# The last step's normalised activations are turned on TensorE, and two additions move from GpSimd to VectorE

### Which function is being tuned?

```python
x = x + layernorm(attention(layernorm(x), Wq, bq, Wk, bk, Wv, bv, Wo, bo))
x = x + layernorm(ffn(layernorm(x), fast_b, w_fc, w_proj, u, v, gate))

def ffn(x, fast_b, w_fc, w_proj, u, v, gate):
    h = bitlinear(x, w_fc) + gate * (x @ v.T @ fast_b.T @ u.T)   # 512 -> 2048, rank 16
    r = maximum(h, 0)
    return bitlinear(r * r, w_proj)                              # 2048 -> 512
```

### What does the change do?

For the last step alone, PE turns each tile of `yb` in four fp32 blocks of 128x128 into a PSUM bank that held attention scores. ACT and DVE read the bank in place of the buffer that the transfer filled. The turns have places of their own in the order, one after each of two pieces of the step before's `ff_out`. The addition of the first residual of the last step (two tiles) and that of the second residual of the last tile go from POOL to DVE. The fp32 identity gets a buffer of its own instead of a part of `yb`, and the output of the step before waits until its tile of `yb` has been turned.

```diff
+LAST_TURN = {33: 0, 37: 1}
...
-        idh = idh.bitcast(F16)
+        idh, idf = idh.bitcast(F16), W["idf"][:]
...
+        def x2_last(part, i):
+
+            return x2T[:, part, :, i * P:(i + 1) * P]
+
+        def last_block(i):
+
+            return Sb[i][:, :].rearrange("p (k n) -> p k n", k=KD)
...
                     for t, p, i in due(it, B_NORM, s, 4, -1):
-                        x2_in(t, i)
+                        if t < NSTEP - 1:
+                            x2_in(t, i)
...
+            def turn_last(t, i):
+
+                pe.wait_ge(M["b_xn"], t * TILES + i + 1)
+                pe.wait_ge(M["S_done"], NSTEP * SLOTS)
+                for k in range(KD):
+                    mm = pe.transpose(Sb[i][:, k * P:(k + 1) * P], yb[:, i, k * P:(k + 1) * P], idf)
+                mm.then_inc(M["x2_block"], 1)
...
+                    for t, p, i in due(it, LAST_TURN, s, 0, -1):
+                        if t == NSTEP - 1:
+                            turn_last(t, i)
...
             def b_hi(t, i):
 
-                act.wait_ge(M[f"x2_in{i}"], (t + 1) * 16)
                 need(act, M["F_full1"], t * NF - 1)
-                act.activation(x2_blocks(0, i), landed(i), ACT.Copy).then_inc(M["b_xh"], 1)
+                if t < NSTEP - 1:
+                    act.wait_ge(M[f"x2_in{i}"], (t + 1) * 16)
+                    act.activation(x2_blocks(0, i), landed(i), ACT.Copy).then_inc(M["b_xh"], 1)
+                else:
+                    act.wait_ge(M["x2_block"], i + 1)
+                    act.activation(x2_last(0, i), last_block(i), ACT.Copy).then_inc(M["b_xh"], 1)
...
                 v.tensor_scalar(yb[:, i], yb[:, i], lnmv[:, 1, 0:1], lnrs[:, 1, 0:1], ALU.subtract,
                                 ALU.mult).then_inc(M["y_n"], 1)
+                if t == NSTEP - 1:
+                    x = x1[:, t % 2, i, :]
+                    v.wait_ge(M["y_n"], n + 1)
+                    v.wait_ge(M[f"xr_in{i}"], (t + 1) * 16)
+                    v.tensor_tensor(x, yb[:, i], x, ALU.add).then_inc(M["x1_done"], 1)
...
+                else:
+                    v.tensor_tensor(x2_last(1, i), last_block(i), x2_last(0, i), ALU.subtract).then_inc(M["b_xl"], 1)
...
                 need(v, M[f"stored{i}"], t * 16)
+                if t == NSTEP - 2:
+                    v.wait_ge(M["x2_block"], i + 1)
                 v.tensor_tensor(yc[:, i, :], Fb[i][:, :], W["s2"][:], ALU.mult).then_inc(M[f"F_free{i}"], 1)
...
+                if n == NSTEP * TILES - 1:
+                    v.wait_ge(M["c_n"], n + 1)
+                    v.tensor_tensor(yc[:, i, :], yc[:, i, :], x1[:, (NSTEP - 1) % 2, i, :], ALU.add).then_inc(M["c_out"], 1)
...
                     for t, p, i in due(it, B_NORM, s, 1, -1):
-                        b_turn(t, i)
+                        if t < NSTEP - 1:
+                            b_turn(t, i)
...
             def first_residual(t, p, i):
                 n = t * TILES + i
+                if t == NSTEP - 1:
+                    return
...
             def second_residual(t, p, i):
                 n = t * TILES + i
+                if n == NSTEP * TILES - 1:
+                    return
...
+            "idf": sb("idf", [P, P], F32),
```

More of the change, by code:

```diff
@@ L274, in steps @@
         vp, vsq = vp.rearrange("p (k c) -> p k c", k=KD), vsq.rearrange("p (k c) -> p k c", k=KD)
-        (v_in, idf, idh, fbT, fb6, bqk, gate, red, redA, bnd, p2, inv, vss, pow_in, pow_ex, pow_out, g23, usq, s1, s2,
+        (v_in, idh, fbT, fb6, bqk, gate, red, redA, bnd, p2, inv, vss, pow_in, pow_ex, pow_out, g23, usq, s1, s2,
          h1, h2, fac, s2c, sW) = carve(
-            yb[:].rearrange("p i d -> p (i d)"), (D, P, P // 2, RANK, LR, 2 * KD, 1, 9, 9, 9, 9, 9, 2, 2, 2, 2, 2, KH, KH,
+            yb[:].rearrange("p i d -> p (i d)"), (D, P // 2, RANK, LR, 2 * KD, 1, 9, 9, 9, 9, 9, 2, 2, 2, 2, 2, KH, KH,
                                                   KD, 2 * KH, 2 * KD, KH, KD, 4))
         v_in, fbT, fb6 = v_in[0:RANK], fbT[0:RANK], fb6[0:RANK]
-        idh = idh.bitcast(F16)
+        idh, idf = idh.bitcast(F16), W["idf"][:]
         bqk = bqk.rearrange("p (w c) -> p w c", w=2)
@@ L302, in steps @@
             dve_step fac_done pool_step fb6_done vp_full pow_in_done pow_done s2_ready s2_full s2_done u_ready u_block u_back
-            xn_in0 xn_in1 xn_in2 xt_in a_nat x_block a_st a_mv a_ve a_rs stat_out stat_in a_sub a_xn a_xh a_xl
+            xn_in0 xn_in1 xn_in2 xt_in a_nat x_block x2_block a_st a_mv a_ve a_rs stat_out stat_in a_sub a_xn a_xh a_xl
             A_full Q_free V_free qk_hi_done qk_lo_done qk_out0 qk_out1 qk_out2 qk_out3 stacked0 stacked1 stacked2 stacked3
@@ L480, in body @@
                     for t, p, i in due(it, B_NORM, s, 4, -1):
-                        x2_in(t, i)
+                        if t < NSTEP - 1:
+                            x2_in(t, i)
                     for t, p, i in due(it, B_NORM, s, 2, -1):
-                        x2_out(t, i)
+                        if t < NSTEP - 1:
+                            x2_out(t, i)
                     for t, p, _ in due(it, XT_SLOT, s, 0, 3):
@@ L992, in body @@
                     for t, p, i in due(it, B_NORM, s, 6, -1):
-                        b_hi(t, i)
+                        if t < NSTEP - 1:
+                            b_hi(t, i)
+                    for t, p, i in due(it, LAST_TURN, s, 1, -1):
+                        if t == NSTEP - 1:
+                            b_hi(t, i)
                     for t, p, (hg, w) in due(it, QK_SLOT, s, 1, 2, QK_EARLY, 1):
@@ L1305, in b_lo @@
                 v.wait_ge(M["b_xh"], t * TILES + i + 1)
-                v.tensor_tensor(x2_blocks(1, i), landed(i), x2_blocks(0, i), ALU.subtract).then_inc(M["b_xl"], 1)
+                if t < NSTEP - 1:
+                    v.tensor_tensor(x2_blocks(1, i), landed(i), x2_blocks(0, i), ALU.subtract).then_inc(M["b_xl"], 1)
+                else:
+                    v.tensor_tensor(x2_last(1, i), last_block(i), x2_last(0, i), ALU.subtract).then_inc(M["b_xl"], 1)
             def z_rest(t):
@@ L1355, in body @@
                     for t, p, i in due(it, B_NORM, s, 7, -1):
-                        b_lo(t, i)
+                        if t < NSTEP - 1:
+                            b_lo(t, i)
+                    for t, p, i in due(it, LAST_TURN, s, 2, -1):
+                        if t == NSTEP - 1:
+                            b_lo(t, i)
                     for t, p, (i, half) in due(it, WO_SLOT, s, 1, -1):
```

### What did one profiled run look like?

The page is one execution under the profiler, slowest core; times in us unless marked ns, Lnnn a source line. Parts: engine busy times, 40 slices in busy tenths (PEclk is TensorE's granted clock), DMA queues, the critical chain, the costliest instruction groups (busy, mean ns, idle before and its releaser), DMA issues.

```text
span 2264.3 us, 61031 instructions
## 1 busy us (share of the span) xinstructions
PE 2185.5 (97%) x20149; PEld 1656.4 (73%) x20149; DVE 1729.6 (76%) x4617; ACT 1640.1 (72%) x4629; POOL 1457.2 (64%) x2554
## 2 busy tenths in 40 slices
PE   6689999999999999999999999999999999999997
PEld 4557777787777777777777877777777777777664
DVE  8786778877788777877778777788777787776764
ACT  6677776777777776777767777777777777677752
POOL 2456666776666676666667766667766667675553
PEclk9799999999999999999999999999999999999999
DMA  7323333323333323332332233332233233322211
GB/s 252 110 89 92 89 97 102 94 74 95 109 89 95 93 79 97 96 105 83 95 102 79 91 103 89 100 94 85 85 99 108 84 100 90 90 79 74 61 39 38
DMA packets 230587, 210.79 MB, mean 93 GB/s; under 512 B 34929, under 2 KB 170097, under 8 KB 229249
## 3 DMA queue, kind: packets, MB, share of 16 engines
q1 hardware_dynamic: 227584, 198.51, 29.7%
q10 hardware_dynamic: 2688, 8.39, 1.1%
HBM read 137.53 MB, written 67.17 MB: 90 GB/s over the span
## 4 chain that ended last, share of the span: by engine, by line
PE 90%; DVE 3%; ACT 2%; issue 2%; DMA 1%; SPq 1%; POOL 1%; POOLq 0%; DVEq 0%; ACTq 0%
PE Ab L649 21%; PE F L719 19%; PE F L746 18%; PE Cb L649 9%; PE Ob L639 7%; PE Tb L619 6%; PE S L603 6%; PE F L731 3%; DMA qk_hop<-qkp 1%; DVE Sm L1199 1%; SPq L466 1%; ACT Sm L878 0%; ACT PT L896 0%; DVE r L1325 0%; DVE yb L1041 0%
## 5 line engine op out<-in xcount | busy, mean ns | idle before, releaser
L896 ACT ACTIVATE PT<-Tb 128x384 f32<-128x384 f32 x896 | 439.7, 491 | 440.1 <-PE Tb L619 436.1
L1199 DVE CUSTOM_DVE_ANT_0 Sm<-S,mask,scales 128x384 f32<-128x384 f32 (+2 forms) x1024 | 572.1, 561 | 219.4 <-PE S L603 213.4
L878 ACT ACTIVATE Sm<-Sm,nmax 128x384 f32<-128x384 f32 (+2 forms) x1024 | 584.5, 571 | 97.8 <-DVE nmax L1199 96.5
L719 PE MATMUL F<-x2T,t 128*128 128x256 f16 x4096 | 489.0, 272 | 0.0
L746 PE MATMUL F<-t,r 128*128 128x512 f16 x2048 | 482.6, 379 | 1.3 <-DVE r L1325 1.2
L719 PEld LDWEIGHTS F<-x2T,t 128*128 128x128 f16 x4096 | 397.9, 98 | 52.2
L649 PE MATMUL Ab<-xT,w_attn 128*128 128x256 f16 x2928 | 365.2, 275 | 2.0 <-DVE w_attn L1053 2.0
L746 PEld LDWEIGHTS F<-t,r 128*128 128x128 f16 x2048 | 197.1, 97 | 197.6 <-DVE r L1325 1.7
L603 PE MATMUL S<-QK 96*128 96x384 f16 (+2 forms) x1280 | 317.2, 280 | 8.5 <-DVE nmax L1199 4.1
L1440 POOL TENSOR_TENSOR lnrs<-lnve,nhalf 128x1 f32<-128x1 f32 x192 | 122.6, 639 | 310.3 <-DVE lnve L1287 128.0
L649 PEld LDWEIGHTS Ab<-xT,w_attn 128*128 128x128 f16 x2928 | 281.8, 98 | 52.2 <-issue 12.3
(11 more groups left out here) (206 smaller groups left out, 3264.1 us busy)
## 6 DMA issues: line engine op xcount, KB each, us to landing
QK<-qk_hop SPq DMA_DIRECT2D x768, 64.0 KB, 2.0
qk_hop<-qkp SPq DMA_DIRECT2D x128, 256.0 KB, 2.2
x<-in_x SPq DMA_DIRECT2D x64, 256.0 KB, 2.9
x_hop<-sq SPq DMA_DIRECT2D x256, 64.0 KB, 1.8
r<-x_hop SPq DMA_DIRECT2D x64, 256.0 KB, 2.7
out<-yb SPq DMA_DIRECT2D x64, 256.0 KB, 2.2
xa<-in_x SPq DMA_DIRECT2D x30, 512.0 KB, 3.7
xa<-in_xt SPq DMA_DIRECT2D x30, 512.0 KB, 4.5
```

The source lines that it names most:

```text
L719: pe.matmul(Fb[b][:, half * STEP:(half + 1) * STEP], W["t1"][:, mc, k, :], x2T[:, part, k, :], start=(half == 0 and k == 0 and part == 0), ...
L878: act.activation(blk, blk, ACT.Exp, bias=nmax[:, hg % 2, j % 8:j % 8 + 1], scale=-1.0, accum_out=sums[:, hg % 2, j % 8:j % 8 + 1]).then_in ...
L896: act.activation(PT[:, tile % NPT].rearrange("p b n -> p (b n)"), Tb[:, 0:WIN], ACT.Exp, bias=1.0, scale=c_score).then_inc(M["T_exp"], 1)
L1199: v.tensor_tensor_reduce(Sm[:, j % NSM, c0:WIN], Sb[j % 2][:, c0:WIN], W["mask"][:, c0:WIN], W["c"][:, 3:4], 3e38, ALU.add, ALU.min, nmax[ ...
```

### How long did it take before?

| what | value |
|---|---|
| time, median of 3 runs (lowest to highest) | 2268.48 us (2265.76 to 2268.63) |
| the profiled execution's own time | 2266.16 us |
| its span in the profile | 2264.3 us |
| PE busy, share of the span | 2185.5 us, 97% |
| DVE busy | 1729.6 us, 76% |
| ACT busy | 1640.1 us, 72% |
| POOL busy | 1457.2 us, 64% |
| PE busy in 2217.8 to 2222.9 us of the span | 0.00 of 5.10 us |
| granted TensorE clock in 2204.0 to 2217.8 us | 1.00 |
| granted TensorE clock in 2222.9 to 2243.5 us | 0.92 |

### What did the forecast say?

PE was taken to bound the kernel, also in its last 70 us. The terms 5.1 + 2.0 - 1.5 + 0.5 + 0.6 = 6.7 us gave about 2261.8 us; predicted was 2261.5 us, range 2258.5 to 2265.5 us.

### Did it help?

The kernel needs nearly the same time, 0.27% less.

| | before | after |
|---|---|---|
| time, median of 9 runs each (lowest to highest) | 2265.45 us (2262.73 to 2268.63) | 2259.27 us (2257.47 to 2261.22) |
| ratio after to before, 95% interval | | 0.9973 (0.9964 to 0.9981) |
| the profiled execution's own time | 2266.16 us | 2257.47 us |
| its span | 2264.3 us | 2255.7 us |
| PE busy | 2185.5 us | 2182.2 us |

The kernel became faster by 0.27%; the interval is 4.3 to 8.2 us of 2265.45. Of the kernel before, four more rows are needed: the start of the last-but-one step's second product, PE's second wait, the start of the last step's first product, and DVE's last evacuation of PE's result.

What follows compares the result with a forecast made beforehand.

Steps and rivals of the forecast that it cites:

- the main mechanism: Last step: the change takes the DRAM trip and DVE's turn off the path to PE's low-rank product; wait of 5.1 us goes.
- The wait for the turned rows goes: Ahead of the last step's low-rank product: PE no longer waits for the remainder of the turned rows, 5.1 us gained.
- The clock stays up behind it: Low-rank product and the eight matmuls after it: 1.31 us, not 2.52, and 1.75, not 2.57; 2.0 us gained.
- Eight turns on PE: Eight fp32 turns added on PE: at most 2.8 us at 345 ns each, overlapping, counted as 1.5 us cost.
- PE's wait for the last activations of the second product: Ahead of the turns: with POOL less in the way, PE's awaited pair comes up to 1 us sooner, 0.5 counted.
- The last addition: At the end: one addition of 1.26 us on POOL becomes about 0.69 us on DVE, 0.6 us gained.
- way to the other side: Second product: late normalised tiles make the turns hold it up, wait moves, clock falls; about 2268 us; no chance of its own.
- the remainder arrive just in time: Second tile, last step: eight matmuls take 1.75 us, rounding and remainder together 1.32 us, so the remainder should be there in time.

### Why was the prediction right?

The main cause of the measured gain is that PE, ahead of the low-rank product that reads them first, no longer waits for the last step's turned rows to come back from DRAM, 5.1 us by the trace, and that without this standstill its clock stays at 2.4 GHz, 1.7 us more. With the turn on PE alone, and the additions left on POOL, the kernel took 2259.59 us, which can't be told from the whole change's 2259.27. With the additions moved alone it took 0.9994 of the time before (0.9984 to 1.0004).

The forecast was 2261.5 us, in a range from 2258.5 to 2265.5. Its terms add up to 6.7 us off the 2268.48 us of the first three runs, which gives 2261.8; the last 0.3 us down to 2261.5 has no term. Measured were 2259.27 us, and over nine runs the kernel before took 2265.45 us, so the gain is 6.2 us by the medians. The direction and the main mechanism held. The forecast time lies 2.2 us above the measured one, as the time that it started from was 3.0 us above the nine runs' median. That the gain of 6.7 us came so near is in part luck: the terms missed in both directions. The terms, one by one, in time from the start of one group of matmuls to the start of the next:

- **The wait for the turned rows goes, forecast 5.1 us.** The trace confirms it: no wait is left. From start to start it was about 5.3 us, as the modelled end of the 32 matmuls ahead of it (7.08 us) lies some 0.16 us behind what they take from start to start at full clock.
- **The clock stays up behind it, forecast 2.0 us.** The mechanism is right, the size too large. The low-rank product and the eight matmuls behind it together took 4.72 us before and 3.05 after: 1.67 us. The forecast had set the two groups' durations of 2.52 and 2.57 us, each of which runs past the start of the next group (by 0.21 and 0.16 us), against a bare rate per column. With the trip kept and the wait filled with 22 matmuls whose result nobody reads, the two took 3.07 us at a granted clock of 1.00, which rules out fresh operands and transfers. The Trainium skill, "TensorE: Matmul & The Clock Gate", Part 1, says that the gate gives either half or full rate, by how busy PE was. The traces here agree: 0.50 over the first group behind the wait with the additions alone, 1.00 over both groups with the wait filled.
- **Eight turns on PE, forecast 1.5 us as a cost.** They cost 0.44 us for each four, 0.88 us in all. The forecast went by 345 ns for each of the fp32 turns ahead of the steps, less some overlap. That number is a median over two kinds: the turns at 9.6 us took 417 to 472 ns each, those at 28.5 us 273 ns, and of the latter four took 0.43 us from their start to the next group's. So the price stood in the trace of the kernel before:

```profile
9.64 1.11 PE L533 MATMUL Tb<-yb,V 128*128 128x128 f32 x4
...
28.48 0.60 PE L533 MATMUL Tb<-yb,V 128*128 128x128 f32 x4
28.91 0.60 PE L533 MATMUL Ob<-yb,V 128*128 128x128 f32 x4
```

- **PE's wait for the last activations of the second product, forecast 0.5 us of at most 1.** This is the term sized worst. The wait of 1.2 us went altogether, about 1.4 us from start to start. The forecast laid the gain on POOL's additions alone; but DVE's own turn of 0.71 us stood in front of the operation that PE waits for, and it is gone. With the turn on PE alone the wait shrank to 0.52 us. The other 0.69 us is the additions' share: from the start of the last-but-one step's second product to the last step's first product it is 16.70 us with the turn alone and 16.01 with the whole change.
- **The last addition, forecast 0.6 us.** It is 0.62 us in the trace, 1.26 on POOL against 0.69 on DVE and a shorter handover. The Trainium skill, "GPSIMD Engine Reference", section 4.1, puts GpSimd at about half VectorE's speed for elementwise work with two inputs; the rows agree, 1.26 to 0.69 us. In the profiled execution the last store then took 1.16 us longer to end the span. With the additions alone, which have the same last addition on DVE, it took 2.48 us as before, so nothing ties this to the change.

The traces' terms give 5.3 + 1.7 - 0.9 + 1.4 + 0.6 = 8.1 us; the whole times give 6.1 us with an interval from 4.3 to 8.2. The upper end of the interval just holds the sum. A part of the 2 us between them can be the scatter of the kernel before: 22 further runs of it have a median of 2266.79 us, and against that the changed kernel is 7.5 us faster. What is left of the difference, if it is real, stays open: no group of the trace shows a loss beside the single store.

The forecast's way to the other side, that PE waits in front of the turns themselves, did not come about: both tiles were normalised ahead of their turns (the second at 2209.83 us, its turn at 2213.27). The forecast saw the remainder arrive just in time, and so it did: it was done 0.14 us ahead of the low-rank product.

### What carries over to other kernels?

Where a long chain through another memory is hidden by other work, look at the last turn of the loop, where that work has run out: here PE waited for the turned rows only once in the whole trace, 5.1 us in the last of 32 steps. Such a standstill can cost more than its length, here 1.7 us on top; read the granted clock of the groups behind it. Price work on PE by times from start to start at full clock, and look whether a median mixes kinds. A part that only moves such a wait forward can be worth little: the additions alone brought the low-rank product 0.7 us sooner, the wait stayed, and in the one execution profiled the slower clock took 0.6 us back.

### What did the runs show of the hardware?

Behind nearly the same standstill (5.14 and 5.16 us) the clock changed at different moments. Over the standstill itself the granted clock was 1.00 in the kernel before and 0.79 with the additions alone, where it had fallen before PE went on. The same 12 and 8 matmuls then took 4.72 us in the one execution, at 0.56 and 0.71 of full clock, and 5.34 us in the other, at 0.50 and 0.52, against 3.05 us at full clock. So the price of such a standstill was not a fixed sum.

Eight fp32 turns of 128x128 with an fp32 identity cost 0.11 us each from start to start when four follow one another, while a single one lasts 0.27 us in the trace; the groups on both sides of them ran at a granted clock of 1.00.
